# A first sweep with a pipeline of four stages behind the gathers instead of six

**Trace summary.** The page is one execution under the profiler, slowest core; times in us unless marked ns, Lnnn a source line. Parts: engine busy times, 40 slices in busy tenths (PEclk is TensorE's granted clock), DMA queues, the critical chain, the costliest instruction groups (busy, mean ns, idle before and its releaser), DMA issues. The chain is left out here.

```text
span 1463.6 us, 26890 instructions
## 1 busy us (share of the span) xinstructions
PE 1237.1 (85%) x8404; PEld 1085.8 (74%) x8404; DVE 560.7 (38%) x2008; ACT 350.5 (24%) x952; POOL 887.9 (61%) x935
## 2 busy tenths in 40 slices
PE   4367888888888888828999999999999999249997
PEld 4245666666776666627899999999999998148886
DVE  5333545455554544321243334333333332041221
ACT  8001222221222223320012222222222234102221
POOL 2777777777777772047777777777777720014442
PEclk8567999999998999955779999999999999659999
DMA  7421122222222221043334443443443421824553
GB/s 245 116 53 51 51 59 57 52 58 56 54 56 58 56 52 26 12 144 99 99 93 124 127 132 112 132 129 111 129 129 111 129 65 55 265 101 152 186 182 101
DMA packets 86558, 147.12 MB, mean 101 GB/s; under 512 B 32561, under 2 KB 57084, under 8 KB 86368
## 3 DMA queue, kind: packets, MB, share of 16 engines
q0 software_dynamic: 37504, 102.29, 24.4%
q1 hardware_dynamic: 48992, 44.05, 9.3%
HBM read 120.38 MB, written 25.49 MB: 100 GB/s over the span
## 5 line engine op out<-in xcount | busy, mean ns | idle before, releaser
L511 POOL DMA_INDIRECT region<-h_table,src_now x392 | 392.4, 1001 | 142.0 <-issue 108.6
L511 POOL DMA_INDIRECT work<-g_table,src_now x392 | 385.1, 982 | 119.0 <-issue 113.8
L538 PE MATMUL ps<-work 128*128 128x128 f32 x784 | 159.7, 323 | 113.1 <-DMA work<-g_table,src_now 84.9
L545 PE MATMUL ps<-region 128*128 128x48 f32 x1568 | 218.4, 296 | 33.0 <-DVE region L616 23.9
L545 PEld LDWEIGHTS ps<-region 128*128 128x128 f32 x1568 | 209.6, 213 | 38.2 <-DVE region L616 24.3
L538 PEld LDWEIGHTS ps<-work 128*128 128x128 f32 x784 | 115.0, 205 | 155.9 <-DMA work<-g_table,src_now 106.4
L639 DVE TENSOR_TENSOR region<-region,ps 128x128 f32 x392 | 113.0, 288 | 236.0 <-PE ps L538 191.2
L818 PE MATMUL ps<-work 128*128 128x256 f32 x400 | 120.5, 456 | 2.6 <-ACT work L935 2.6
L1673 PE MATMUL ps<-region,work 128*128 x512 | 116.5, 381 | 0.0
L645 DVE TENSOR_TENSOR region<-region,ps 128x96 f32 x98 | 25.0, 255 | 225.1 <-PE ps L548 220.7
L1673 PEld LDWEIGHTS ps<-region,work 128*128 128x128 f32 x512 | 95.6, 192 | 11.9
(11 more groups left out here) (236 smaller groups left out, 1677.0 us busy)
## 6 DMA issues: line engine op xcount, KB each, us to landing
rows<-work SPq DMA_DIRECT2D x25, 512.0 KB
region<-in_Wd SPq DMA_DIRECT2D x8, 1024.0 KB, 11.9
work<-g_table,src_now POOLq DMA_INDIRECT x392, 2.5
region<-h_table,src_now POOLq DMA_INDIRECT x392, 2.8
work<-in_xT SPq DMA_DIRECT2D x5, 640.0 KB, 8.9
h_table<-work SPq DMA_DIRECT2D x25, 128.0 KB, 1.8
rows<-x SPq DMA_DIRECT2D x25, 128.0 KB
x<-in_x SPq DMA_DIRECT2D x4, 640.0 KB, 11.1
```

The lines of the kernel that those rows point to most:

```text
L511: g.indirect_dma_start(self.ring[:, j, :], None, self.table, bass.IndirectOffsetOnAxis(ap=self.m.src_now[:, j:j + 1], axis=0)).then_inc(se ...
L538: mm = pe.matmul(m.ps[:, k % 2, (j % SG) * P:(j % SG + 1) * P], self.ring[:, j, :], m.hot0[:, j % (2 * SG), :], start=True, stop=True)
L545: pe.matmul(m.ps[:, k % 2, c * GWIN:(c + 1) * GWIN], self.ring[:, j, c * P:(c + 1) * P], m.hot1[:, j, :], start=(j % SG == 0), stop=(j % S ...
```

**Starting point.**

- median of 3 runs: 1460.92 us (1457.93 to 1464.46)
- profiled execution: 1465.34 us, span 1463.6 us
- busy: TensorE, loads, VectorE, ScalarE, GpSimd: 85%, 74%, 38%, 24%, 61%

**Task.**

```python
t = einsum('nd,rdo->rno', layernorm(x), weight)           # weight: 8 relations from 4 bases
x = x + relu(segment_sum(t[etype, src], dst) + bias)
h = layernorm(x)
gates = softmax(h @ gW + gb); topv, topi = top_k(gates, 2); topw = softmax(topv)
shared = relu(relu(h @ sW1 + sb1) @ sW2 + sb2) @ sW3 + sb3
experts = the same three layers for 4 experts (128, 64, 256 wide)
x = x + shared + sum of the two chosen experts, weighted by topw
h = layernorm(x)                                          # the table that the second sweep gathers
```

**Modification.** The stages behind the sweep become `agg, ffn, mix, out`, at two, three, four and five turns behind it. The first norm is made at the start of the experts' turn, the second at the start of the out turn, both after window group 0. Experts, mix and out read blocks i-3, i-4 and i-5 (before i-4, i-5 and i-7). 25 + 5 turns in all. GpSimd's power moves from between its gather groups 2 and 3 to between groups 0 and 1. TensorE has its first aggregation and the spread of the gate's weights ahead of the transposes, and the mix's layer 3 ahead of the third group of sums. VectorE closes mix, statistics and variance ahead of window group 3 and not behind it. The scalar engine's order is unchanged; its conditions `first(i, n)` and its block numbers follow the stages.

GpSimd and the number of turns:

```diff
                 if sweep:
                     s.gather_start(g, p)
                     s.gather_rows(g, 2 * p)
-                if p == 1 and (stages[2] or stages[5]):
+                if p == 0 and (ffn or out):
                     g.wait_ge(varied, has_var.reg)
                     has_var.up()
                     g.tensor_tensor(m.rstd[:, :], m.mv[:, :, 1], m.half_neg[:, :], ALU.pow).then_inc(rooted, 1)
                 if sweep:
                     s.gather_rows(g, 2 * p + 1)
-        turns(g, turn, 6, tail=1)
+        turns(g, turn, 4, tail=1)
```

TensorE:

```diff
                     pe.transpose(m.ps[0:NE0 + 1, L1B, 2 * P:3 * P], m.w5, m.ident[:, :]).then_inc(wt_task, 1)
+                if agg:
+                    ...
+                    aggregate(0)
+                if mix:
+                    pe.wait_ge(wt_done, wt.reg)
+                    ...
+                    mm.then_inc(spread, 1)
                 if ffn:
                     ...
                     t.then_inc(turned1, 1)
-                if agg:
-                    ...
-                    aggregate(0)
-                if ffn:
                     pe.wait_ge(in_tT, tt.reg)
                     tt.up()
                 if out:
                     ...
                     t.then_inc(turned2, 1)
                 ...
                 if sweep:
                     s.sums(pe, 1)
-                if mix:
-                    ...
-                    mm.then_inc(spread, 1)
-                if sweep and not last_sweep(i):
-                    s.sums(pe, 2)
                 if agg:
                     aggregate(1)
                 if mix:
                     ...
                     pe.matmul(o, m.wT[0:NE0 + 1, :], m.b3[0:NE0 + 1, :], start=False, stop=True).then_inc(l3_task, 1)
                 if sweep and not last_sweep(i):
+                    s.sums(pe, 2)
                     s.sums(pe, 3)
```

VectorE:

```diff
                 window(0, 0, 1, 2, 3)
+                if ffn or out:
+                    v.wait_ge(rooted, root.reg)
+                    root.up()
+                if ffn:
+                    ...
+                    v.tensor_scalar(flat(m.hn1), m.x[:, one(i - 3), :], ...).then_inc(norm1, 1)
+                if out:
+                    ...
+                    v.tensor_scalar(flat(m.hn2), m.x[:, one(i - 5), :], ...).then_inc(norm2, 1)
+                if mix:
+                    ... (the product with the spread weights, from ahead of window(2, 0))
                 if more:
                     s.one_hots(v, i, 2)
                 ...
+                if agg:
+                    ... (aggregation added to x, and its bn_stats)
                 window(2, 0)
                 ...
                 if more:
                     s.one_hots(v, i + 1, 0)
-                if agg:
-                    ... (aggregation added to x)
-                window(3, 0)
-                ... (window group 3, the gate's last steps)
-                    s.one_hots(v, i + 1, 1)
                 if mix:
                     ... (mix added to x)
-                if norm_1 or norm_2:
-                    ... (both norms, bn_stats of the aggregation)
                     v.bn_stats(m.stats[:, 1, :], ...).then_inc(st_step, 1)
                 if agg or mix:
                     ...
                     v.tensor_scalar(m.mv[:, :, 1], m.mv[:, :, 1], EPS, None, ALU.add).then_inc(varied, 1)
+                window(3, 0)
+                ... (window group 3, the gate's last steps)
+                if more:
+                    s.one_hots(v, i + 1, 1)
```

More of the change, by code:

```diff
@@ L769, in turn @@
                     sp.wait_ge(norm2, ready.reg)
-                    sp.dma_start(io["h_table"][at(i - 7), :], m.hn2).then_inc(stored, 16)
+                    sp.dma_start(io["h_table"][at(i - 5), :], m.hn2).then_inc(stored, 16)
                     ready.up()
@@ L773, in turn @@
                     s.indices(sp, i + 1, halves=1 if isinstance(i, int) and i == NIT - 2 else 2)
-            turns(sp, turn, 6, tail=2)
+            turns(sp, turn, 4, tail=2)
             sp.wait_ge(stored, 16 * NB)
@@ L785, in turn @@
             def turn(i, stages):
-                sweep = stages[0]
+                sweep, agg, ffn, mix, out = stages
                 for p in range(2):
@@ L824, in turn @@
             def turn(i, stages):
-                sweep, agg, norm_1, ffn, mix, norm_2, out = stages
+                sweep, agg, ffn, mix, out = stages
                 if sweep:
@@ L831, in turn @@
                     pe.transpose(m.ps[0:NE0 + 1, L1B, 2 * P:3 * P], m.w5, m.ident[:, :]).then_inc(wt_task, 1)
-                if (ffn or out) and not first(i, 8):
+                if agg:
+                    if not first(i, 3):
+                        pe.wait_ge(x_agg, agfree.reg)
+                        agfree.up()
+                    aggregate(0)
+                if mix:
+                    pe.wait_ge(wt_done, wt.reg)
+                    wt.up()
+                    if not first(i, 5):
+                        pe.wait_ge(x_mix, l3free.reg)
+                        l3free.up()
+                    for q in range(2):
+                        mm = pe.matmul(m.ps[:, L3, q * P:(q + 1) * P], m.sel[0:NE0, q, :], m.wT[0:NE0, :],
+                                       start=True, stop=True)
+                    mm.then_inc(spread, 1)
+                if (ffn or out) and not first(i, 6):
                     pe.wait_ge(in_hT, t2free.reg)
@@ L840, in turn @@
                     t.then_inc(turned1, 1)
-                if agg:
-                    if not first(i, 3):
-                        pe.wait_ge(x_agg, agfree.reg)
-                        agfree.up()
-                    aggregate(0)
-                if ffn:
                     pe.wait_ge(in_tT, tt.reg)
@@ L856, in turn @@
                 if ffn:
-                    if not first(i, 5):
+                    if not first(i, 4):
                         pe.wait_ge(a2_done, l2free.reg)
@@ L863, in turn @@
                     mm.then_inc(logit_task, 1)
-                    if not first(i, 5):
+                    if not first(i, 4):
                         pe.wait_ge(a1_done, l1free.reg)
                         l1free.up(2)
-                if mix:
-                    pe.wait_ge(wt_done, wt.reg)
-                    wt.up()
-                if ffn:
                     for k in range(6):
@@ L914, in turn @@
                     mm.then_inc(l2_task, 1)
-            turns(pe, turn, 6, tail=1)
+            turns(pe, turn, 4, tail=1)
         @block.scalar
@@ L936, in turn @@
                 if mix:
-                    if not first(i, 6):
+                    if not first(i, 5):
                         act.wait_ge(l3_task, wtfree.reg)
@@ L957, in turn @@
                     t2.up()
-                    act.activation(m.hT[:, :, at(i - 7)], m.ps[:, TR, D:2 * D].rearrange("p (c n) -> p c n", c=2),
+                    act.activation(m.hT[:, :, at(i - 5)], m.ps[:, TR, D:2 * D].rearrange("p (c n) -> p c n", c=2),
                                    ACT.Copy).then_inc(in_hT, 1)
@@ L988, in turn @@
                     ins.then_inc(a2_done, 1)
-            turns(act, turn, 6, tail=1)
+            turns(act, turn, 4, tail=1)
         @block.vector
@@ L1025, in turn @@
                 window(0, 0, 1, 2, 3)
+                if ffn or out:
+                    v.wait_ge(rooted, root.reg)
+                    root.up()
+                if ffn:
+                    if not first(i, 4):
+                        v.wait_ge(turned1, n1free.reg)
+                        n1free.up()
+                    v.tensor_scalar(flat(m.hn1), m.x[:, one(i - 3), :], m.mv[:, 0, 0:1], m.rstd[:, 0:1],
+                                    ALU.subtract, ALU.mult).then_inc(norm1, 1)
+                if out:
+                    if not first(i, 6):
+                        v.wait_ge(turned2, n2free.reg)
+                        n2free.up()
+                        v.wait_ge(stored, st.reg)
+                        st.up(16)
+                    v.tensor_scalar(flat(m.hn2), m.x[:, one(i - 5), :], m.mv[:, 1, 0:1], m.rstd[:, 1:2],
+                                    ALU.subtract, ALU.mult).then_inc(norm2, 1)
+                if mix:
+                    v.wait_ge(a2_done, a2in.reg)
+                    a2in.up()
+                    v.wait_ge(spread, spr.reg)
+                    spr.up()
+                    v.tensor_tensor(m.a2[:, 1:3, :], m.a2[:, 1:3, :], m.ps[:, L3, 0:2 * P].rearrange(
+                        "p (c n) -> p c n", c=2), ALU.mult).then_inc(weighted, 1)
                 if more:
@@ L1045, in turn @@
                 gate_step(v.tensor_scalar, prob, expo, m.gcol[:, 2:3], None, ALU.mult, wait=False)
[L1046 to L1052, removed]
+                if agg:
+                    xa = m.x[:, one(i - 2), :]
+                    v.wait_ge(agg_half, ag.reg)
+                    ag.up(2)
+                    v.scalar_tensor_tensor(out=xa, in0=flat(m.ps[:, AG, 0:D]), scalar=0.0, in1=xa, op0=ALU.max,
```

(26 more changed lines are left out.)

**Predicted.** The prediction took GpSimd's gathers to set the sweep's turn, with a new loop of about 21.1 us leaving no slack. From 1461 us it took 8 for the drain and added 4 for the loop: 1457 us, range 1449 to 1475.

**Outcome.** Slower: a run takes 3.7% more time than it did.

| | before | after |
|---|---|---|
| median | 1459.43 us (4 runs) | 1515.22 us (1509.54 to 1518.30, 4 runs) |
| ratio | 1 | 1.0372, 95% interval 1.0328 to 1.0416 |
| profiled execution, span | 1465.34, 1463.6 us | 1509.54, 1507.8 us |
| GpSimd from power to power in the sweep, mean | 21.33 us | 23.42 us |
| variance of the last full sweep turn to the last `hT` | 72.2 us | 74.6 us |

A forecast was written before the change was run, and what follows sets the result against it.

The forecast's parts named there:

- 8 us gained in the drain: After the last gathers: dropping a 9.45 us turn and one of about 1 us, less time taken back, leaves 8 us gained.
- 4 lost in the sweep: Sweep: the new loop was expected to cost 4 us over 21 turns.
- the gathers set the turn before: First sweep's 25 turns: GpSimd sets the pace, powers 21.2 us apart with sixteen gathers between; TensorE and VectorE wait.
- a new loop comes into being, with no slack left: Sweep turn: TensorE waits for VectorE's window 0 and norm, VectorE's last windows for the mix; as long as GpSimd's turn.
- about 21.1 us: Length of the new sweep loop, summed piece by piece from the start of window 0 to the next window 0.
- the 0.2 us a turn that followed: Sweep: expected cost of the new loop per turn, 4 us over 21 turns.
- the first term that was too small: Start of the loop's sum: windows and norm, from the start of window 0, put at 1.9 us.
- the unlucky case: TensorE's clock low inside the loop: aggregation 3.6 instead of 1.9 us, loop 22 us, 1473 us; slower by over 0.5%: 0.28.
- 0.6 us more was allowed for each: Four drain turns: about 0.6 us taken back in each, as TensorE waits for the eviction of the first transposes.
- 0.9 us more was allowed at most: Drain turn without aggregation: the 0.6 us of a drain turn and about 0.3 us more.
- the power would find the variance just in time: GpSimd, after the first gather group: the power needs the variance some 5 us into the turn and finds it there.

**Why the prediction was wrong.**

The change shortens a pipeline by two stages: it makes the norm in the turn that uses it, has the variance ahead of the last window group, and moves layer 3 ahead of the third group of sums. It was predicted to take 1457 us, 8 us gained in the drain and 4 lost in the sweep. It took 1515.22 us, 3.7% more.

**The main cause.** In the sweep, where GpSimd's gathers allow a turn of 21.3 us, the changed kernel has a closed loop of work through TensorE, VectorE and the scalar engine that takes 21.9 to 25.9 us, 23.4 on the mean. 21 turns of 2.1 us more are 44 us. With only the third group's sums put back ahead of the second aggregation and layer 3 the changed kernel took 1462.28 us, no more than the kernel before (ratio 1.0008, 0.9985 to 1.0031). So this order on TensorE decides it. It does so only together with the short pipeline: the same order in the kernel before took 1458.18 us (ratio 0.9976). In the long pipeline VectorE's late windows delay nothing that the next turn starts with. In the short one they delay TensorE's next start by way of the scalar engine's copy.

**That the gathers set the turn before** was right: GpSimd's idle time before the change was issue time, and eight filler matmuls a turn in that kernel, which added TensorE work and raised its clock, left the 21.3 us unchanged.

**That a new loop comes into being, with no slack left** was right, and it was found by the right means, by adding start to start. **The step that failed is its length, "about 21.1 us", and the 0.2 us a turn that followed.** Two things were wrong in it.

First, the route. I closed the loop through window 0 and the norm. The one that bound went through window group 3: the scalar engine's copy for the first aggregation waits until the last turn's windows are all added, and in the changed kernel it waited 2.88 us for that. In the prediction's sum it is the first term that was too small. From the start of window 0 to the transposes it had 1.9 us, and it took 3.4 us in a turn of 21.9 us (293.45 to 296.83) and 4.0 us in one of 25.9 us (315.35 to 319.38), as the late copy, the aggregation and the spread came first. With window group 3 put back ahead of the mix, that wait shrank and the norm's route took over, with TensorE waiting 1.95 us for it; the kernel took 1510.68 us. Both routes were too long.

Second, and larger, the clock. I priced every piece at the high clock and kept the low one for the unlucky case, at 22 us a turn, with only the aggregation slower. In the changed kernel it is the usual case, and it reaches further. TensorE waits in small pieces of 0.5 to 1.7 us between the fourth group's sums and the first aggregation, and each turn then begins its aggregation at the low level of 1.2 GHz, in 3.0 to 3.8 us where 1.89 are needed at 2.4 GHz. In about every second turn the low clock lasts through the experts' layer 1, 5.44 instead of 2.92 us. From the first aggregation to the second group's sums it took 8.7 or 12.7 us, and 7.0 at the high clock. With 13.2 us for the rest, the loop is 20.2 us at the high clock, less than GpSimd's turn. Eight idle matmuls put into those waits brought the kernel to 1481.25 us, although they are more work, and every second turn of its loop took 20.18 us. The Trainium skill, page "TensorE: Matmul & The Clock Gate", section "HAM oscillation — how this bites in real kernels", tells of a loop whose wait for data lets the gate fall back, so that every next piece starts at the low clock. The trace agrees in kind, with 3.75 us for an aggregation that takes 1.89, though the waits are mostly for other engines and none of them is longer than 1.7 us.

**The 8 us of the drain** weren't there. From the last full sweep turn's variance to the last transposed block it took 72.2 us in eight turns before and 74.6 us in six after. Two drain turns with aggregation grew from 13.5 and 13.6 to 16.2 and 16.3 us, where 0.6 us more was allowed for each. A turn with experts and mix and without aggregation grew from 9.45 to 13.5 us, where 0.9 us more was allowed at most. In this one, norm, transposes, eviction and layer 1 now stand one behind the other, and layer 1 took 5.47 us at the low clock. In the kernel with the third sums put back, at 1462.28 us, the same stretch took 71.7 us: two turns fewer were worth half a microsecond. A pipeline's turn count and its turn length are not two things; what the stages overlapped before is paid in the turns that are left. This was read from traces and not tried by itself.

**That the power would find the variance just in time** was wrong. It waited up to 3.9 us. In the changed kernel GpSimd had time to spare: two more powers a turn, 1.9 us of work, left the time at 1508.12 us. It is not free everywhere. In the kernel with the filler matmuls, whose loop is short enough in every second turn, the power's waits for the variance come to 0.87 us a turn, and that is about all that its sweep still loses (0.84 us a turn).

**What stays open** is why long and short turns alternate, and how the loss divides between order and clock. The trace has a hint on the first: in a long turn the power holds the gathers for 3.9 us, at the end of the next turn TensorE waits twice for gathered rows (0.49 and 0.74 us), and right behind these waits the clock falls for the next long turn. No run tried this link by itself. Order and clock are not additive, since either remedy alone takes most of the loss away.

**What to carry to other kernels.**

A pipeline stage that looks like idle depth can be what keeps a turn's end from reaching back to the next turn's start. Before taking it out, follow every wait at the start of the new turn, those of helper copies too, back to the end of the last one, and add the loop up at the low TensorE clock as well as the high one, to see whether it stays below the turn that the slowest engine sets. If such a loop binds, first move work whose result is needed only later, here layer 3, behind the work that another engine stands waiting for.

**What the runs showed of the hardware.**

TensorE's granted clock fell without any long wait. In the changed kernel it averaged 0.75 from one first aggregation to the next, a turn in which the engine was busy for 21.9 of 25.9 us and its longest single wait was 1.7 us. From 313.6 to 327.2 us it stood at 0.50, the level of 1.2 GHz, although the engine was busy for 12.0 of these 13.6 us; in the 17.1 us before that it was busy for 14.5 us and the clock was 1.00. Filler brought the mean over 200 to 500 us from 0.83 to 0.95. In the kernel before, the same filler raised the clock too and the time stayed within 0.3%.
